# Second output as a cubic form of the inputs, with its weight tensor formed on the chip

### Which function is being tuned?

```python
x1  = einsum('bhd,bmd,hmj->bjd', x, x, W0.reshape(32, 32, 128))
x2  = einsum('bhd,bjd,hjk->bkd', x, x1, W1.reshape(32, 128, 128))
out = concatenate([x1, x2], axis=1).sum(-1)          # (512, 256)
```

### Which lines change?

The sum over dims is moved inside. With `V[u,v,h,k] = sum_j W0[(u,v),j] W1[(h,j),k]`, the second output is `sum_{u,v,h} T[u,v,h,b] V[u,v,h,k]` with `T[u,v,h,b] = sum_d x[b,u,d] x[b,v,d] x[b,h,d]`. The first output is the contraction of `G[u,v,b] = sum_d x[b,u,d] x[b,v,d]` with `W0`. There is no first layer any more. The kernel works in these parts:

- Weights. 24 products (128x128 by 512 columns) form parts of `V` that belong, by symmetry, to other rows; ScalarE copies each into one of four staging buffers of 256 KB, and SyncE stores it to device memory in rows of 512 bytes. 2 more rounds go the same way, each of four narrow products, and 12 rounds stay in SBUF (`v1`, `v2`). The stored parts are read back in another order of rows, and VectorE adds them.
- Triple products, in 16 rounds of 32 batch rows. VectorE forms 128 + 128 + 16 pair products with dims on the partitions, TensorE multiplies them with a block-diagonal `x` (eight products of 128 by 128 columns, sixteen of 64 by 64 columns, eight of 64 by 128 columns, the narrow ones in pairs at two column positions of the array), ScalarE copies the four results out.
- Contraction, after rounds 8 and 16: 32 + 16 + 4 products of 256 columns for the second output and 8 for the first. The sums for the last two groups (`te`) go through device memory and come back with other rows.

The block-diagonal `x` comes from DMA into cleared buffers. The output is stored turned. TensorE has no products on zeros at its start any more. The diff, cut to its core:

```diff
-def cin_kernel(nc, x_table, x_last, x_dims, w0_tile3, w0_rest, w0_last, w1, out):
-...
+        def sem(name):
...
+        t1 = sb("t1", [P, FIELDS, CHUNK_B])
...
+        te_slots = sb("te_slots", [P, 2, SLOTS_EACH, SIDE_B])
+        gram = sb("gram", [P, 2, GRAM_SLOTS, SIDE_B])
+        stages = gram[:, :, :, :].rearrange("p c k b -> p (c k b)").rearrange("p (s n) -> p s n", s=STAGES)
...
+        v2 = sb("v2", [P, HALF, J])
+        ve = sb("ve", [P, SLOTS_EACH, J])
...
+            def load_x(u):
+                r = u % 2
+                if u >= 2:
+                    sp.wait_ge(te_done, UNIT * (u - 1))
+                cols = slice(u * UNIT_GROUPS * FIELDS, (u + 1) * UNIT_GROUPS * FIELDS)
+                sp.dma_start(x[r][:, :, :].rearrange("p g f -> p (g f)"), x_dims[:, cols])\
+                    .then_inc(x_loaded[r], 16)
+                wide = slice(u * UNIT_GROUPS * X_COLS, (u + 1) * UNIT_GROUPS * X_COLS)
+                sp.dma_start(xe[r][:, :, :].rearrange("p g f -> p (g f)"), x_wide[:, wide])\
+                    .then_inc(x_loaded[r], 16)
...
+            def store_moved(i):
+                k, part = divmod(i, 3)
+                q, s = k // 2, i % STAGES
+                fields = slice(k * PIECE_FIELDS, (k + 1) * PIECE_FIELDS)
+                stage = stages[:, s, :].rearrange("p (w j) -> p w j", j=J)
+                sp.wait_ge(v_copied, i + 1)
+                if part < 2:
+                    partner = q * EIGHT + part * 4
+                    sp.dma_start(d_block[fields, partner:partner + 4, :, :].rearrange("w v h j -> (v h) w j"), stage)\
+                        .then_inc(v_stored[s], 16)
...
+            def store_extra(e):
+                i = MOVED + e
+                s = i % STAGES
...
+            def store_te(c):
+                sp.wait_ge(te_copied, CHUNK_OCTS * (c + 1))
...
+                    sp.dma_start(d_te[side, 0:FIELDS + EXTRA, :, :].rearrange("e h b -> e (h b)"),
+                                 te[rows, :, :].rearrange("p h b -> p (h b)")).then_inc(te_stored, 16)
...
+                sp.wait_ge(te_stored, 32 * (c + 1))
+                if c > 0:
+                    sp.wait_ge(acc_done, c)
...
+                sp.dma_start(te_slots[:, :, :, :].rearrange("p c k b -> p c (k b)"), slots)\
+                    .then_inc(te_slots_loaded, 16)
...
+                sp.dma_start(gram[:, :, :, :].rearrange("p c k b -> p c (k b)"), grams).then_inc(gram_loaded, 16)
...
+            sp.dma_start(w_rows_sb[:, :, :].rearrange("p k j -> p (k j)"), w0_rows).then_inc(w_rows_loaded, 16)
+            for i in range(MOVED):
+                store_moved(i)
+            for e in range(EXTRA_ROUNDS):
+                store_extra(e)
+            for s in range(STAGES):
+                uses = len(range(s, MOVED, STAGES))
+                extra = sum((MOVED + e) % STAGES == s for e in range(EXTRA_ROUNDS))
+                sp.wait_ge(v_stored[s], 16 * (uses + 4 * extra))
+            load_moved1(0)
+            load_moved2(0)
+            load_extra()
+            load_moved1(1)
+            load_x(2)
+            load_moved2(1)
+            for u in range(3, UNITS):
+                if u == UNITS // CHUNKS + 1:
+                    store_te(0)
+                load_x(u)
+            store_out(0)
+            store_te(1)
+            store_out(1)
...
+            def cross(v, h):
+                dve.tensor_tensor(w_cross[:, v, h], w0_sb[:, v, h], turned[:, v, h], ALU.add).then_inc(w_cross_made, 1)
...
+            def products(o):
...
+                if o >= 2:
+                    dve.wait_ge(t1_done, 2 * (o - 1))
+                    dve.wait_ge(t2_done, o - 1)
+                dve.tensor_tensor(z1[r][:, :, 0:32], x[u % 2][:, groups, :], x[u % 2][:, groups, :], ALU.mult)\
+                    .then_inc(z1_made, 1)
...
+            def add1(k, part):
+                slots = slice(part * ADD_SLOTS, (part + 1) * ADD_SLOTS)
...
+                    dve.wait_ge(moved1_loaded[k], 16 * (9 if k == 0 else 8))
+                    dve.wait_ge(v_copied, V_PIECES)
+                if k == 1:
+                    dve.wait_ge(v1_added, part + 1)
+                dve.tensor_tensor(v1[:, slots, :], v1[:, slots, :], moved1[k][:, slots, :], ALU.add).then_inc(v1_added, 1)
...
+            for o in range(OCTS):
+                products(o)
+                if o == 4:
+                    for part in range(4):
+                        add1(0, part)
+                    add2(0)
+                if o == 5:
+                    for part in range(4):
+                        add1(1, part)
+                    add_extra()
+                if o == 6:
+                    add2(1)
...
+                act.wait_ge(v_done, i + 1)
+                if i < STAGED:
+                    s = i % STAGES
+                    if i >= STAGES:
+                        act.wait_ge(v_stored[s], 16 * (i // STAGES))
+                    target = stages[:, s, :]
+                elif i < STAGED + PIECES:
...
+                act.activation(target, bank, ACT.Copy).then_inc(v_copied, 1)
...
+            def copy_t1(o, side):
+                quad = 2 * o + side
+                at = side * SIDE_B + (o % CHUNK_OCTS) * QUAD_B
+                act.wait_ge(t1_done, quad + 1)
+                act.activation(t1[:, :, at:at + QUAD_B], t1_ps[quad % 3][:, :].rearrange("p (b h) -> p h b", h=FIELDS),
+                               ACT.Copy).then_inc(t1_copied, 1)
...
+            for i in range(V_PIECES):
+                copy_v(i)
+            for o in range(OCTS):
+                c = o // CHUNK_OCTS
+                if c > 0 and o % CHUNK_OCTS == 0:
+                    act.wait_ge(t_used, c)
+                    act.wait_ge(te_stored, 32 * c)
+                copy_t1(o, 0)
+                copy_t1(o, 1)
+                copy_t2(o)
+                copy_te(o)
+                if c > 0 and o % CHUNK_OCTS == 0:
+                    copy_acc(c - 1)
+            copy_acc(CHUNKS - 1)
...
+                for k in range(PIECES):
+                    q = k // 2
+                    pe.wait_ge(w1_loaded[k], 16)
+                    for part in range(2):
+                        v = q * EIGHT + part * 4
+                        pe.matmul(free_bank(3 * k + part)[:, :], w_cross[:, v:v + 4, :].rearrange("p v h -> p (v h)"),
+                                  w1_piece(k), start=True, stop=True).then_inc(v_done, 1)
+                    sibling = (q ^ 1) * EIGHT
+                    pe.matmul(free_bank(3 * k + 2)[:, :], w_half[:, sibling:sibling + EIGHT, :].rearrange("p v h -> p (v h)"),
+                              w1_piece(k), start=True, stop=True).then_inc(v_done, 1)
...
+            def natural_products():
+                pe.wait_ge(w_pairs_made, PAIR_OPS)
+                i = MOVED
+                for e in range(EXTRA_ROUNDS):
...
+                    for c in range(4):
+                        last = pe.matmul(bank[c * 32:(c + 1) * 32, :], w_extra[:, :, :].rearrange("p c e -> p (c e)"),
+                                         w1_piece(e * 4 + c), start=True, stop=True, tile_position=(0, c * 32))
...
+                for k in range(PIECES):
+                    pe.matmul(free_bank(i)[:, :], w_pairs1[:, :], w1_piece(k), start=True, stop=True).then_inc(v_done, 1)
...
+            def cubes(o):
+                u, r = o // UNIT, o % 2
+                first = (o % UNIT) * OCT
+                if o % UNIT == 0:
+                    pe.wait_ge(x_loaded[u % 2], 16 * X_LOADS * (u // 2 + 1))
+                pe.wait_ge(z1_made, Z1_OPS * (o + 1))
...
+                    for i in range(QUAD):
+                        g = side * QUAD + i
+                        last = pe.matmul(t1_ps[quad % 3][:, i * P:(i + 1) * P], z1[r][:, g, :], xb[u % 2][:, :, first + g, :],
+                                         start=True, stop=True)
...
+                pe.wait_ge(z2_made, o + 1)
...
+                for g in range(OCT):
+                    cols = slice(g * 64, (g + 1) * 64)
+                    pe.matmul(t2_ps[r][0:64, cols], z2[r][:, g, 0:64], xb[u % 2][:, :, first + g, HALF:FIELDS],
+                              start=True, stop=True, tile_position=(0, 0))
+                    last = pe.matmul(t2_ps[r][64:128, cols], z2[r][:, g, 64:128], xb[u % 2][:, :, first + g, 0:HALF],
+                                     start=True, stop=True, tile_position=(0, 64))
...
+                if o >= 2:
+                    pe.wait_ge(te_copied, o - 1)
+                for i in range(QUAD):
+                    for side in range(2):
+                        g = side * QUAD + i
+                        last = pe.matmul(te_ps[r][side * 64:(side + 1) * 64, i * P:(i + 1) * P], xe[u % 2][:, first + g, :],
+                                         xb[u % 2][:, :, first + g, :], start=True, stop=True, tile_position=(0, side * 64))
...
+            def output(c):
+                pe.wait_ge(t1_copied, 2 * CHUNK_OCTS * (c + 1))
+                pe.wait_ge(t2_copied, CHUNK_OCTS * (c + 1))
```

(251 more changed lines are left out.)

588 lines of the change are left out of this document (166 added, 422 removed).

### What does the profiler show before the change?

How to read it: one execution, slowest core, us unless ns; L and a number is a source line. 1 busy time by engine, 2 the same in 40 slices (tenths; PEclk the granted TensorE clock), 3 DMA queues, 4 the chain that set the end, 5 groups by cost and what they waited for, 6 DMA issues and landing times.

```text
span 206.3 us, 4045 instructions
## 1 busy us (share of the span) xinstructions
PE 189.4 (92%) x1052; PEld 143.0 (69%) x1052; DVE 147.1 (71%) x209; ACT 158.1 (77%) x340; POOL 3.0 (1%) x19
## 2 busy tenths in 40 slices
PE   7496899999979999998989999998989999998895
PEld 6133566666649977676769977676769967676794
DVE  0598888889799538999999438899999438894000
ACT  2016999999899269999999169999999169999800
POOL 5000000000000000000000000000000000000000
PEclk9999999999999999999999999999999999999999
DMA  4999998989999936779898846779798836700000
GB/s 146 298 384 282 369 299 294 289 295 318 339 335 299 313 118 209 222 230 317 233 315 237 265 139 206 221 232 306 231 298 272 297 95 208 224 32 0 0 3 25
DMA packets 27513, 47.44 MB, mean 230 GB/s; under 512 B 3056, under 2 KB 5872, under 8 KB 27504
## 3 DMA queue, kind: packets, MB, share of 16 engines
q1 hardware_dynamic: 26928, 46.81, 70.8%
q10 hardware_dynamic: 576, 0.52, 0.7%
HBM read 46.79 MB, written 0.52 MB: 229 GB/s over the span
## 4 chain that ended last, share of the span: by engine, by line
ACT 36%; PE 24%; issue 12%; DVE 10%; SPq 10%; DMA 6%; ACTq 1%; DVEq 0%
PE out_ps L614 14%; ACT xblock L404 12%; ACT z_high L380 8%; SPq L180 7%; DVE z L267 5%; ACT g_sb L413 4%; ACT x_sb L392 4%; ACT z_last_high L387 4%; DMA w_rest_sb<-w_rest 3%; ACT x_turned L396 3%; PE x_ps L515 2%; DMA views<-x_table 2%; DVE z L263 2%; PE turned_ps L567 2%; PE g_ps L580 2%
## 5 line engine op out<-in xcount | busy, mean ns | idle before, releaser
L404 ACT ACTIVATE xblock<-x_by_dim 32x128 f32<-32x128 f32 (+1 forms) x128 | 55.3, 432 | 2.4
L296 DVE TENSOR_TENSOR z_low<-z,z_high 128x1024 fp32r<-128x1024 f32 x30 | 36.7, 1225 | 16.4 <-ACT z_high L380 16.4
L267 DVE TENSOR_TENSOR z<-views 128x1024 f32<-128x1024 f32 x32 | 39.0, 1220 | 3.9 <-DMA views<-x_table 3.9
L580 PE MATMUL g_ps<-xblock,x_turned 128*128 128x132 f32 x256 | 34.3, 277 | 2.0 <-ACT x_turned L396 1.1
L567 PEld LDWEIGHTS turned_ps<-ident,x_sb 128*128 128x128 f32 x126 | 14.4, 141 | 27.9 <-ACT x_sb L392 20.7
L263 DVE TENSOR_TENSOR z<-views 128x512 f32<-128x512 f32 x32 | 21.9, 686 | 16.4 <-PE x_ps L515 11.4
L580 PEld LDWEIGHTS g_ps<-xblock,x_turned 128*128 128x128 f32 x256 | 31.5, 190 | 2.8 <-issue 2.8
L515 PE MATMUL x_ps<-z,w_tile_sum 128*128 128x512 f32 x64 | 32.9, 596 | 0.3 <-DVE z L263 0.2
L380 ACT ACTIVATE z_high<-z 128x1024 fp32r<-128x1024 f32 x30 | 31.8, 1059 | 1.8 <-DVE z L267 1.2
L505 PE MATMUL x_ps<-z_low,w_high 128*128 128x512 f32 x72 | 31.2, 433 | 0.0
L614 PE MATMUL out_ps<-w_sb,g_sb 128*128 128x128 f32 x256 | 29.2, 275 | 0.0
(11 more groups left out here) (41 smaller groups left out, 144.2 us busy)
## 6 DMA issues: line engine op xcount, KB each, us to landing
views<-x_table SPq DMA_DIRECT2D x128, 256.0 KB, 4.5
factors<-x_last SPq DMA_DIRECT2D x32, 256.0 KB, 4.5
x_by_dim<-x_dims SPq DMA_DIRECT2D x16, 128.0 KB, 4.0
w_sb<-w SPq DMA_DIRECT2D x8, 256.0 KB, 4.4
out<-out_sb ACTq DMA_DIRECT2D x4, 128.0 KB, 2.3
w_rest_sb<-w_rest SPq DMA_DIRECT2D x1, 385.5 KB, 6.3
w_tile_sb<-w_tile SPq DMA_DIRECT2D x1, 128.0 KB, 3.3
w_last_sb<-w_last SPq DMA_DIRECT2D x1, 128.0 KB, 6.1
```

The costliest lines, as they stand in the source:

```text
L267: dve.tensor_tensor(z[p][:, 0:2, :], views[p][:, 0:1, :].broadcast_to([P, 2, STEP_COLS]), views[p][:, 1:3, :], ALU.mult).then_inc(z_made, 1)
L296: dve.tensor_tensor(z_low[p][:, 0:2, :], z[p][:, 0:2, :], z_high[p][:, 0:2, :].bitcast(F32), ALU.subtract).then_inc(z_lows, 2 if split == ...
L404: act.activation(xblock[p][rows, :, 0:FIELDS, b], x_by_dim[rows, bass.ds(step, 1), :, :].rearrange("p s g h -> p (s g) h"), ACT.Copy).then ...
L580: last = pe.matmul(g_ps[k][:, column:column + GCOLS], x1_turned[:, g, :], xblock[p][:, g, :, :].rearrange("p h b -> p (h b)"), start=True, ...
```

### How long did it take before?

| quantity | value |
|---|---|
| time, median of 3 (range) | 206.72 us (206.72 to 206.92) |
| span of the profiled execution | 206.3 us |
| TensorE matmul busy | 189.4 us, 92%, 1052 instructions |
| TensorE weight load busy | 143.0 us, 69% |
| VectorE busy | 147.1 us, 71%, 209 instructions |
| ScalarE busy | 158.1 us, 77%, 340 instructions |
| GpSimd busy | 3.0 us, 1% |
| moved by DMA | 47.44 MB, mean 230 GB/s |

### What happened to the run time?

Slower: a run takes 8.4% more time than it did.

The kernel with the cubic form takes 224.31 us (223.64 to 224.80), the kernel before 206.82 us on the same chip (206.72 to 207.13). The ratio is 1.084 (95% interval 1.0819 to 1.0861): it is slower by 17.5 us, where 196 us was forecast. The profiled execution has a span of 223.0 us.

What follows compares the result with a forecast made beforehand. TensorE was taken to bound nearly all of the kernel before; for the new one, weights 57, triple products 78, additions 6, contraction 52 and end 3 us in a row gave 196 us, range 180 to 214.

Steps and rivals of the forecast that it cites:

- weights, until the triple products begin: Weight phase at the start: 16 us of loads, 33 us for 26 stores, 7 us for the last 12 copies; about 57 us.
- 16 rounds of triple products: Middle of the kernel: TensorE pays about 4.9 us a round, 78 us in all, while VectorE and ScalarE work hides.
- re-reads and additions between rounds 4 and 7: Additions to the weights, 16 us of VectorE between those rounds, were to hold TensorE for some 6 us.
- contraction: Last main part: 60 products of 256 columns in each of two halves, 0.43 us each, 52 us.
- end: Final copy and store after the last products: about 3 us.
- this danger for the weight phase: Waits in the weight phase could bring back the half pace at which the first products of the kernel before ran.
- 40 ns a packet: Output queue time per packet; with 512 packets in a 256 KB store, 1.28 us a store, 33 us for 26.
- the extra pairs: Part of each round of triple products on TensorE, taken as 1.0 to 1.7 us a round.
- 1.78 ns a column: TensorE's price for f32 products, from a 128x128 by 128-column product at 0.228 us in the kernel before.
- The round trip of the extra sums: In the contraction: about 10 us, hidden under the first 48 products.
- The strongest way to the other side: Stores slower than 40 ns a packet, 12 us more, and narrow TensorE products not overlapping, 8 us more: 216 us.

### Why was the prediction wrong?

The forecast was 196 us (180 to 214), faster than before with a chance of 0.72. Measured were 224.31 us against 206.82 us. The sum, term by term, against the trace of the kernel after:

| term | predicted | measured |
|---|---|---|
| weights, until the triple products begin | 57 us | 45.2 us |
| 16 rounds of triple products | 78 us (4.9 each) | 63.0 us (3.94 each) |
| re-reads and additions between rounds 4 and 7 | 6 us | 59.4 us |
| contraction | 52 us | 52.2 us (2 x 26.1) |
| end | 3 us | 3.2 us |

The 59.4 us are what the other terms leave of the span of 223.0 us.

**The main cause: the stored weight products are read back too slowly and ahead of x, and TensorE waits.** Left out together with their additions, the kernel takes 166.3 us and not 224.3 us, so they cost 58.0 us. This is the term that failed. The prediction gave it 6 us, for the additions on VectorE alone. The re-reads themselves, 6.55 MB, appear in no term of the sum: neither their time nor `x` behind them on the queue, although the diff has SyncE issue them ahead of the next `x`.

- *Rate, 24.0 us.* The largest re-reads, 3.7 MB, go onto 8, 16 or 32 partitions at a time. During the first one 112 GB/s were moved. With one transfer each, the same bytes on the same queue, the first onto 128 partitions ran at 355 GB/s, the second onto 96 at 211 GB/s, and the kernel took 200.3 us. With 32 partitions at a time, 218 GB/s, it took 203.3 us (one execution). With the narrow targets kept and only the source made even, all 16 DMA engines were busy at 110 to 135 GB/s, and the time was 223.9 us. Loads of 256 KB each onto 128 partitions ran at 389 GB/s in the same kernel, so small transfers are not the reason. What limits the rate is the narrow target. The Trainium skill, "SBUF — State Buffer", section on the DMA port swizzle, says that bandwidth follows how many of 16 ports the partitions reach, with about 109 GB/s for partitions 0 to 15, 218 for 0 to 31 and 436 for all as its asymptotes. The runs agree for the first two, with 110 to 135 and 218 GB/s; 355 GB/s for all stays below its figure.
- *What is left, 34.0 us: the time of all re-reads at the better rate, order and dependence, additions.* These were not separated. With the large re-reads at the better rate, round 4 still waited 16.2 us for `x` behind the re-reads, and round 6 13.5 us more (`x` is loaded in units of two rounds). In the kernel after, the second wait came about thus: SyncE, which works in order, waited until 106.8 us for an addition before it could issue the last re-read and then `x` of unit 3, whose buffers had been free since 66.6 us. With `x` issued by ScalarE instead, and the slow re-reads kept, the kernel took 213.7 us: 10.7 us back. What faster re-reads and an own queue for `x` give together was not run, nor `x` ahead of the re-reads on the one queue.
- *Clock, within the 59.4 us.* TensorE idled from 66.6 to 98.8 us. Its granted clock was 0.50 (1.2 GHz) from 65 us on, after 4.9 us of idle time in round 3, and full again from 102.4 us, when it had worked since 98.8 us. In the next wait it fell again, the last time from 116 to 129.7 us. The eight full products of round 6 took 3.75 us against 1.98 us at 2.4 GHz. The slow clock is a follow-on cost of the waits, some 2 us for round 6; in round 4 the same 2 us lay beside the additions. The prediction named this danger for the weight phase. There the first two 512-column products ran at half pace (3.41 us, against 1.88 us for a later two), as the first products of the kernel before had, though the clock column says 1.00; from about 10 us on the pace was full.

**The weights were 12 us sooner.** The prediction took 40 ns a packet from stores of other sizes and got 1.28 us a store. In the trace of the kernel after the copies into the staging buffers follow each other every 0.92 us (26.32, 27.25, 28.18 us), and the last copies took about 0.5 us, partly beside TensorE's work. The pace alone, 0.36 us less for each of 26 stores, gives 9 of the 12 us.

**The rounds were 15 us sooner in all.** The prediction gave 1.75 us to the sixteen products of 64 columns, which is about its price per column with the products one after another, and 1.0 to 1.7 us to the extra pairs. Measured were 0.98 us and 0.98 us, since the two at different column positions ran at the same time: their records start 0.00 to 0.01 us apart. The Trainium skill, "TensorE: Matmul & The Clock Gate", part on packing small matmuls, says that matmuls at different tile positions of the array run concurrently, and the trace agrees.

**The contraction came out right, its price not by the working given.** 32 products of 256 columns took 14.01 us, 0.438 us each, against the 0.43 us of the prediction. But its own 1.78 ns a column gives 0.46 us and 55 us in all; where the 0.43 us comes from it doesn't say. The round trip of the extra sums was hidden.

The two estimates that were too long, by 12 and 15 us, hid part of the error: had the re-reads cost their 6 us, the same sum would have come to 169 us, below the range. The strongest way to the other side was named as slow stores and narrow products that don't overlap; neither came true. The way that did come true, loads of `x` behind other transfers on one queue, wasn't in the prediction.

### What carries over to other kernels?

Give every transfer in the diff a term of its own: its bytes, its rate for the partitions that it lands on, and what stands behind it on the same queue. Re-reads of 16 KB rows onto 8 to 32 partitions at a time ran at a third of the rate of one onto 128 (112 against 355 GB/s), and busy DMA engines don't show it: compare GB/s with the share. And when an issuing engine works in order, ask of every wait in it which later, unrelated load it holds back.

### What did the runs show of the hardware?

- Re-reads onto 8 to 32 partitions at a time, most onto 16, ran at 110 to 135 GB/s with all DMA engines busy (share 1.00 to 1.01), onto 32 at 218 (1.00), onto 128 at 355 (0.96), but onto the 96 from partition 32 on at 211 (0.91). I had first taken the few busy engines for the cause.
- A source in 4-by-4 order confined the transfers to few engines (share 0.34 against 1.01 for an even source), and cost no time that could be told beside the narrow target: 226.4 us (one execution) against 221.0 to 223.9 us. The Trainium skill, "DMA: Bandwidth & Descriptors", section on why a DMA increments its semaphore by 16, says that the number of engines is taken from the slowest dimension of the access patterns, so 4 of 16 for this one; the share agrees with that roughly.
- With slow re-reads in flight, SyncE was held in issuing: four transfers took 13.2 us to issue, against 2.69 us for four of the same shape 7 us earlier. What held it the profile doesn't show.
- Re-reads in flight seem to delay TensorE's instructions too. TensorE sat for 4.9 us in the middle of round 3 (60.61 to 65.50 us) with nothing to wait for that the views show. In all six kernels with re-reads there is a gap at this very instruction, and it ends 1.4 to 1.7 us after the end of a 16 KB packet of the DMA queue for instructions: packet 62.1 to 64.0 us in the kernel after, 64.2 to 66.6 us with the even source, where the gap is the longest, with 8.2 us from start to start. With 32 rows or one transfer at a time the packet ended by 59.8 us and the gap shrank to 0.6 and 0.3 us from start to start. Without re-reads the packet came at 53.0 us, and there is no gap (0.1 us from start to start, as elsewhere in the group). No run tests this as the cause; the pause delayed nothing that `x` didn't delay more, but the clock fell to half in it.
